# Second layer of a routed mixture: the late tile table made in three pieces, and a drain on GpSimd in the loop

**Profiler page.** How to read it: one execution, slowest core, us unless ns; L and a number is a source line. 1 busy time by engine, 2 the same in 40 slices (tenths; PEclk the granted TensorE clock), 3 DMA queues, 4 the chain that set the end, 5 groups by cost and what they waited for, 6 DMA issues and landing times.

```text
span 497.3 us, 11045 instructions
## 1 busy us (share of the span) xinstructions
PE 413.2 (83%) x2871; PEld 361.2 (73%) x2871; DVE 286.5 (58%) x1062; ACT 289.0 (58%) x728; POOL 233.9 (47%) x250
## 2 busy tenths in 40 slices
PE   2999999926499999999999501888998986999994
PEld 1566677926499999989999501666686735999994
DVE  6978363888534444434444324465688566566763
ACT  3584656794166666666666302113564675888883
POOL 2005500037534444545445177777767572555553
PEclk9999899765589999999999855798899978999999
DMA  6920000004012222222223122122149433333320
GB/s 202 290 94 1 0 1 1 2 0 171 22 51 65 64 68 66 68 63 65 64 70 61 50 53 54 48 53 54 53 148 340 149 131 117 105 110 94 104 76 12
DMA packets 44804, 40.25 MB, mean 81 GB/s; under 512 B 7637, under 2 KB 39642, under 8 KB 44512
## 3 DMA queue, kind: packets, MB, share of 16 engines
q1 hardware_dynamic: 37664, 24.57, 16.8%
q0 software_dynamic: 7104, 15.26, 11.4%
HBM read 25.51 MB, written 14.75 MB: 81 GB/s over the span
## 4 chain that ended last, share of the span: by engine, by line
PE 69%; DVE 11%; DMA 6%; issue 5%; POOL 4%; ACT 3%; POOLq 0%; DVEq 0%; ACTq 0%
PE bank L856 18%; PE bank L849 18%; PE bank L826 11%; PE bank L683 6%; DMA xg<-rows,src 4%; PE bank L840 3%; PE bank L761 3%; PE bank L727 3%; POOL xd L590 3%; DVE stats L1268 2%; PE bank L695 2%; PE bank L740 2%; POOL xpad_lo L620 1%; PE bank L712 1%; PE bank L784 1%
## 5 line engine op out<-in xcount | busy, mean ns | idle before, releaser
L849 PE MATMUL bank<-xgT,hidden 128*128 128x128 f32 x880 | 119.1, 279 | 4.6 <-issue 3.2
L856 PE MATMUL bank<-ws,hidden 128*128 128x128 f32 x880 | 117.9, 277 | 0.8 <-issue 0.8
L849 PEld LDWEIGHTS bank<-xgT,hidden 128*128 128x128 f32 x880 | 109.6, 196 | 5.3 <-issue 3.9
L856 PEld LDWEIGHTS bank<-ws,hidden 128*128 128x128 f32 x880 | 107.7, 193 | 1.8 <-issue 0.8
L629 POOL DMA_INDIRECT xg<-rows,src x71 | 68.5, 965 | 76.8 <-PE bank L840 48.9
L590 POOL DMA_INDIRECT xd<-by_slot,pos_i x64 | 61.8, 965 | 28.6 <-issue 18.6
L1635 DVE TENSOR_SCALAR y<-bank,wt 128x128 f32<-128x128 f32 x71 | 25.0, 351 | 81.4 <-PE bank L856 81.4
L1123 ACT ACTIVATE hidden<-bank 128x512 f32<-128x512 f32 x71 | 42.4, 597 | 44.4 <-PE bank L849 44.4
L636 POOL DMA_INDIRECT result<-xd,to x39 | 38.4, 984 | 41.5 <-DVE to L1647 26.7
L1118 ACT ACTIVATE hidden<-bank,b_cols 128x128 f32<-128x128 f32 x156 | 44.6, 368 | 16.6 <-PE bank L849 16.6
L1618 DVE COPY ws<-w 128x512 f32 x110 | 49.8, 453 | 0.6 <-issue 0.6
(11 more groups left out here) (214 smaller groups left out, 740.8 us busy)
## 6 DMA issues: line engine op xcount, KB each, us to landing
w<-in_L_ffn_W SPq DMA_DIRECT2D x16, 512.0 KB, 6.1
ws<-sorted_rows SPq DMA_DIRECT2D x39, 129.0 KB, 2.1
by_slot<-y SPq DMA_DIRECT2D x71, 64.0 KB
rows<-xd SPq DMA_DIRECT2D x2, 1040.0 KB, 5.0
X<-in_x SPq DMA_DIRECT2D x8, 256.0 KB, 5.7
sorted_rows<-void SPq DMA_DIRECT2D x9, 129.0 KB, 3.2
xg<-rows,src POOLq DMA_INDIRECT x71, 2.7
xd<-by_slot,pos_i POOLq DMA_INDIRECT x64, 2.5
```

The lines of the kernel that those rows point to most:

```text
L849: ins = pe.matmul(to_, w1_tile[t.r][:, k * P:(k + 1) * P], xgT[t.r][:, :], start=True, stop=True)
L856: ins = pe.matmul(p_y[t.r][:, 0:P], hT[t.r][:, k * P:(k + 1) * P], w2_tile[t.r][:, k, :], start=(k == 0), stop=(k == FC - 1))
```

**Old kernel.**

| what | value |
| --- | --- |
| median of 3 runs | 497.79 us (494.68 to 500.39) |
| profiled execution, its own time | 499.05 us |
| span of the profiled execution | 497.3 us |
| mean granted TensorE clock | 0.898 |
| busy: PE / DVE / ACT / POOL | 83% / 58% / 58% / 47% |
| PE busy from 400 to 420 us, granted clock | 13.98 of 20.00 us, 0.83 |
| PE busy from 420 to 440 us, granted clock | 19.82 of 20.00 us, 0.92 |
| PE busy from 440 to 480 us, granted clock | 40.00 of 40.00 us, 1.00 |

**Computes.**

```python
def _L1_ffn_ref(x, Ws, bs, W1, b1, W2, b2):
    xt = x.reshape(-1, Dd)                      # 4096 x 128
    probs = jax.nn.softmax(xt @ Ws + bs, axis=-1)
    prob_max = jnp.max(probs, axis=-1)
    routes = jnp.argmax(probs, axis=-1)
    onehot = jax.nn.one_hot(routes, W1.shape[0], dtype=xt.dtype)
    def expert_ffn(w1, bb1, w2, bb2):           # 128 -> 512 -> 128
        h = jax.nn.gelu(xt @ w1 + bb1, approximate=False)
        return h @ w2 + bb2
    y = jax.vmap(expert_ffn)(W1, b1, W2, b2)
    out = jnp.einsum('te,etd->td', onehot, y)
    out = out * prob_max[:, None]
```

**Modification.**

`late_tiles()` is cut in three. The counts that it begins with (11 small operations) become `late_counts()`, called right behind `take_w` of tile 0, two steps earlier in VectorE's program. The first half of `tiles_from` (the experts of the tiles) stays behind `y` of tile 0, and the second half (the rows of the tiles) is put behind `y` of tile 1. Operations and results are the same. Apart from that GpSimd drains ahead of its waits for every tile of the loop with `u` 0; the loop has two rounds of eight tiles, so the drains stand before the scatters of tiles 16 and 24.

```diff
--- before.py
+++ after.py
@@ -630,6 +630,8 @@
                             out=xg[0][t.u][:, :], out_offset=None,
                             in_=rows, in_offset=bass.IndirectOffsetOnAxis(ap=src[t.u][:, 0:1], axis=0)).then_inc(xg_loaded[t.u], 16)
                     else:
+                        if t.u == 0 and not isinstance(t.i, int):
+                            pool.drain()
                         t.wait(pool, ym_ready)
                         t.wait(pool, to_ready, first(1))
                         pool.sem_inc(held[2], 1)
@@ -1375,17 +1377,19 @@
                 then(v.tensor_reduce(cnt[:, 4, :], cnt2[:, :, :], AX, ALU.add))
                 then(v.scalar_tensor_tensor(cnt[:, 3, :], cnt[:, 4, :], 1.0 / P, cnt[:, 1, :], ALU.mult, ALU.add))
 
-            def tiles_from(a, b, step_, first_row):
+            def tiles_from(a, b, step_, first_row, parts=(0, 1)):
 
                 m = b - a
                 tall = [P, m, E]
-                then(v.tensor_tensor(past[:, 0:m, :], slot_no[:, 0:m, None].to_broadcast(tall), cnt[:, 3:4, :].to_broadcast(tall), ALU.is_ge))
-                then(v.tensor_reduce(tab[:, 3, 0:m], past[:, 0:m, :], AX, ALU.add))
-                v.tensor_scalar(exp_tab[:, 1, a:b], tab[:, 3, 0:m], float(E - 1), None, ALU.min)
-                then(v.tensor_tensor(past[:, 0:m, :], past[:, 0:m, :], step_.to_broadcast(tall), ALU.mult))
-                then(v.tensor_reduce(tab[:, 0, 0:m], past[:, 0:m, :], AX, ALU.add))
-                then(v.scalar_tensor_tensor(tab[:, 1, 0:m], slot_no[:, 0:m], float(P), tab[:, 0, 0:m], ALU.mult, ALU.add))
-                v.tensor_scalar(row_tab[:, a:b], tab[:, 1, 0:m], first_row, float(E * CAP), ALU.add, ALU.min).then_inc(exp_tab_ready, 1)
+                if 0 in parts:
+                    then(v.tensor_tensor(past[:, 0:m, :], slot_no[:, 0:m, None].to_broadcast(tall), cnt[:, 3:4, :].to_broadcast(tall), ALU.is_ge))
+                    then(v.tensor_reduce(tab[:, 3, 0:m], past[:, 0:m, :], AX, ALU.add))
+                    v.tensor_scalar(exp_tab[:, 1, a:b], tab[:, 3, 0:m], float(E - 1), None, ALU.min)
+                if 1 in parts:
+                    then(v.tensor_tensor(past[:, 0:m, :], past[:, 0:m, :], step_.to_broadcast(tall), ALU.mult))
+                    then(v.tensor_reduce(tab[:, 0, 0:m], past[:, 0:m, :], AX, ALU.add))
+                    then(v.scalar_tensor_tensor(tab[:, 1, 0:m], slot_no[:, 0:m], float(P), tab[:, 0, 0:m], ALU.mult, ALU.add))
+                    v.tensor_scalar(row_tab[:, a:b], tab[:, 1, 0:m], first_row, float(E * CAP), ALU.add, ALU.min).then_inc(exp_tab_ready, 1)
 
             def early_tiles():
 
@@ -1401,7 +1405,7 @@
                 v.scalar_tensor_tensor(left_at[:, :], taken[:, :], float(P), region[:, 0, :], ALU.mult, ALU.add)
                 tiles_from(0, EARLY, cnt[:, 2:3, :], 0.0)
 
-            def late_tiles():
+            def late_counts():
 
 
                 then(v.tensor_tensor(cnt[:, 0, :], region[:, UNITS, :], region[:, 0, :], ALU.subtract))
@@ -1413,7 +1417,10 @@
                 v.tensor_tensor(starts[:, 0:E], left_at[:, :], cnt[:, 4, :], ALU.subtract)
                 then(v.tensor_scalar(starts[:, E:E + 1], cnt[:, 3, E - 1:E], -float(P), float(E * CAP), ALU.mult, ALU.add))
                 then(v.tensor_tensor(cnt[:, 2, :], starts[:, 1:E + 1], starts[:, 0:E], ALU.subtract))
-                tiles_from(EARLY, NTILE[1], cnt[:, 2:3, :], starts[:, 0:1])
+
+            def late_tiles(part):
+
+                tiles_from(EARLY, NTILE[1], cnt[:, 2:3, :], starts[:, 0:1], (part,))
 
             def weights():
 
@@ -1616,6 +1623,8 @@
                         t.wait(v, ym_done, RING)
                         at = bass.ds(v.snap(offsets[t.u], min_val=0, max_val=E - 1) * P, P)
                         v.tensor_copy(w2_tile[t.r], w2[:, :, at]).then_inc(w2_ready, 1)
+                        if l and isinstance(t.j, int) and t.j == 0:
+                            late_counts()
                     if part == "take_w1":
                         t.wait(v, h_done, RING)
                         at = bass.ds(v.snap(offsets[t.u], min_val=0, max_val=E - 1) * P, P)
@@ -1636,8 +1645,8 @@
                         else:
                             ins = v.scalar_tensor_tensor(y[1][t.u], p_y[t.r][:, 0:P], xg[1][t.u][:, P:P + 1], xg[1][t.u][:, ROW:], ALU.mult, ALU.add)
                         ins.then_inc(ym_ready, 1)
-                        if l and isinstance(t.j, int) and t.j == 0:
-                            late_tiles()
+                        if l and isinstance(t.j, int) and t.j < 2:
+                            late_tiles(t.j)
                     if part == "src":
                         t.wait_round(v, xg_loaded, 1)
                         v.tensor_copy(src[t.u][:, :], src_tab[:, bass.ds(t.j, 1)]).then_inc(src_ready, 1)
```

**Effect.** Change in run time: -1.3%.

The changed kernel takes 491.84 us (median of 6 runs, 488.64 to 494.14), the kernel before beside it 497.91 us (6 runs). The ratio is 0.9873, 95% interval 0.984 to 0.9907: 1.3% faster, or 6.3 us (4.6 to 8.0). The forecast was 493.6 us with a range of 490.5 to 497.5. It gave a change within 1% a chance of 0.56 and one of over 1% faster 0.38.

The account below looks back on a forecast made before the run. TensorE was taken to set the pace in the second mixture, one tile each 1.90 us. The stop's 4.8 us less 0.6 us remaining gave 4.2 us gained: 493.6 us, range 490.5 to 497.5.

Parts of the forecast that it names:

- the stop: Second mixture, tile 3: TensorE idles 3.21 us for weights behind VectorE's late table; 4.8 us with the slow matmuls.
- The pieces in VectorE's program: VectorE, second mixture: counts (2.2 us) fit a 2.78 us pause; table pieces 1.0 and 1.25 us; some 0.6 us stop left.
- The slow products behind the stop: TensorE's first eight-product group after idling at tile 3 takes 2.05 us, later ones 1.06; 1.56 us of the cost.
- The drains: GpSimd, in the loop: called the doubt; a short drain vanishes in about 0.6 us slack per tile.
- The strongest way to the other side: Each GpSimd drain takes 8 us, scatters 4 to 8 us late, kernel about 500 us; slower by over 1%: 0.06.

**Why the prediction was right on the stop and wrong on the drains.**

The prediction expected 4.2 us: 4.8 us for TensorE's stop and the slow products behind it, less 0.6 us that would remain of the stop. The measured 6.3 us (4.6 to 8.0) lie above that. The 491.84 us are inside the range of 490.5 to 497.5, but they hold a gain of about 1.4 us by the drains that the prediction had put at nothing.

**The main cause.** The kernel is faster because VectorE's late table no longer stands in one block of 4.42 us ahead of the weight copy that TensorE needs for tile 3 of the second mixture. TensorE's stop there, 3.21 us, became 0.62 us one tile later, and from the first group of the mixture to tile 4 it is 8.08 us instead of 12.22. With the three pieces alone and no drains the kernel took 492.15 us against 496.12 us (ratio 0.9937, 0.9902 to 0.9971). With the counts alone moved, TensorE stopped for 1.03 us and tile 4 came 8.54 us behind the first one instead of 12.22.

**The pieces in VectorE's program: right.** The prediction placed the 2.2 us of counts in a pause of 2.78 us (they took 409.25 to 411.41 and left 0.54 us), half a table of 1.0 us behind y of tile 0 (1.00 us) and about 0.6 us of stop at tile 4 (0.62 us). From the first group to tile 4 it expected a gain of 4.2 us; the two traces show 12.22 - 8.08 = 4.14 us.

**The slow products behind the stop: a real cost, but not in every execution.** The prediction counted 1.56 of its 4.8 us for them, from one trace. Windows of the timeline show the granted clock behind the stop in three traces that all have the stop. Columns: window, its length, busy us (and count) of TensorE, its weight loads, VectorE, ScalarE and GpSimd, granted clock, DMA share, GB/s. First the kernel before:

```profile
417.00:420.00 3.00, 0.00 (x0) 0.00 (x0) 2.73 (x13) 0.72 (x3) 0.00 (x0) 0.98 0.26 41
420.00:422.00 2.00, 1.82 (x8) 1.85 (x9) 1.94 (x9) 0.00 (x0) 0.00 (x0) 0.50 0.00 0
422.00:424.00 2.00, 2.00 (x15) 2.00 (x14) 0.26 (x3) 1.62 (x6) 0.98 (x1) 0.67 0.24 66
```

Then the kernel with the drains alone:

```profile
414.80:415.30 0.50, 0.44 (x4) 0.47 (x5) 0.49 (x2) 0.00 (x0) 0.00 (x0) 1.00 0.00 0
415.30:415.80 0.50, 0.50 (x6) 0.50 (x5) 0.45 (x3) 0.00 (x0) 0.00 (x0) 0.59 0.00 0
415.80:416.40 0.60, 0.60 (x4) 0.60 (x4) 0.60 (x4) 0.00 (x0) 0.00 (x0) 0.50 0.00 0
...
417.00:419.00 2.00, 2.00 (x12) 2.00 (x11) 0.63 (x3) 1.17 (x5) 0.00 (x0) 0.55 0.33 74
419.00:420.00 1.00, 1.00 (x11) 1.00 (x10) 0.58 (x3) 0.34 (x2) 0.55 (x1) 1.00 0.00 0
```

And the kernel before without its drain ahead of the mixture:

```profile
413.60:416.80 3.20, 0.02 (x1) 0.00 (x1) 2.92 (x13) 0.77 (x4) 0.39 (x1) 1.00 0.24 67
416.80:418.00 1.20, 1.17 (x10) 1.20 (x11) 1.14 (x5) 0.00 (x0) 0.00 (x0) 1.00 0.06 14
418.00:420.00 2.00, 2.00 (x20) 2.00 (x19) 1.75 (x8) 1.61 (x7) 0.98 (x1) 1.00 0.24 63
```

Behind 3.21 us without work the clock is at its lower level, 0.50 or 1.2 GHz, in the first. Behind 3.39 us it is still at 1.00, or 2.4 GHz, for the first half microsecond of work in the second, and then falls to 0.50. Behind the same 3.21 us it stays at 1.00 in the third. From tile 3 to tile 5 it is 5.36 us in the first (425.54 - 420.18), 5.49 us in the second (420.35 - 414.86) and 3.86 us in the third (420.69 - 416.83). The rows of TensorE's timeline, tile 5 with the drains alone, and tiles 3 to 5 without the drain ahead of the mixture:

```profile
420.35 1.06 PE L851 MATMUL bank<-xgT,hidden 128*128 128x128 f32 x8
```

```profile
416.83 1.13 PE L848 MATMUL bank<-xgT,hidden 128*128 128x128 f32 x8 [3.21 <-issue]
...
418.80 1.06 PE L848 MATMUL bank<-xgT,hidden 128*128 128x128 f32 x8
...
420.69 1.06 PE L848 MATMUL bank<-xgT,hidden 128*128 128x128 f32 x8
```

So the stop costs 3.2 to 3.4 us in all three, and the slow products 1.5 and 1.6 us more in two of them and nothing in the third. None of the three traces without a long stop (0.31 to 1.03 us) has slow products in this stretch. The Trainium skill (TensorE: Matmul & The Clock Gate, Part 1) says that the gate knows only these two levels and that the point of change shifts between runs of one kernel. The traces agree on the levels, 0.50 and 1.00 where a window lies clear of a change; the point of change differs between three kernels with the same instructions here, and none of them was traced twice. How often it falls here was not counted.

**The drains: wrong.** This is the step that failed. The prediction saw them only as a cost that GpSimd's slack of about 0.6 us a tile might hide, and put nothing for them in the sum. They hid, as expected: two pauses of 3.51 and 2.71 us on GpSimd, made up again by the seventh and the sixth scatter behind them, with TensorE busy for all of the 40 us around them. But they also bring about 1.4 us. When the kernel ends, GpSimd drains, and this takes 3.00 us with 15 indirect transfers since its last drain, 4.45 us with 39 and 10.41 us with 135: 0.06 us for each one more. SyncE has seen the last rows land 2.4 to 2.5 us behind the start of the last scatter in all of them, so all of the drain beyond that is bare span. A drain in the loop settles 16 and then 8 transfers while TensorE works, and leaves 15 for the end. With the drains alone the kernel took 494.04 us against 496.12 us (ratio 0.9975, 0.995 to 0.9999), and the tail behind the last scatter fell from 4.45 to 3.04 us. With the old drain ahead of the second mixture taken out it took 501.6 us (ratio 1.0148), and the tail grew to 10.4 us.

**The strongest way to the other side: it did not come, and its size was misread.** The prediction feared 8 us for each drain, from the gap of 8.82 us on GpSimd ahead of the second mixture. That gap was indeed a drain, but of 64 fetches and 32 row scatters. The drains in the loop have 16 and 8 to settle. Their rows measure 3.535 and 2.411 us. The price of one grows with the transfers ahead of it, and a gap beside its count of transfers would have hinted at that.

**What stays open.** The change measured 6.3 us (4.6 to 8.0); the traces locate 4.14 + 1.46 = 5.6 us, and the two parts of the change run alone add up to 3.1 + 1.2 = 4.3 us by their ratios and to 4.0 + 2.1 = 6.1 us by their medians, with intervals as wide as the rest. Whether an execution falls to the lower clock behind the stop moves its time by 1.5 us. Why it falls in one execution and not in another stays open.

**To carry to other kernels.**

A small serial calculation on an engine that does not set the pace costs nothing, until it stands ahead of an operation that the pacing engine needs. Then cut it, and put the pieces into pauses that the timeline shows. Look at the exit of the program as at any stage: compare when the last data have landed with when each engine's closing drain ends, and count GpSimd's indirect transfers since its last drain. An earlier drain, where GpSimd has slack, takes that work off the end; in the changed kernel only 489.6 - 489.3 = 0.3 us is left of it.

**What the runs showed of the hardware.**

- A drain on GpSimd takes time for each indirect transfer since the last one: at the program's exit 3.000, 4.445 and 10.409 us for 15, 39 and 135 of them, that is 0.060 to 0.062 us for each one more, and the same within 2 ns in two kernels with 15 and in three with 39. The transfers had landed before it ended: with 135 of them SyncE was through its wait for the last rows at 490.5 us, and the drain went on to 498.2. In the loop, with 16 and 8 of them, it took 3.535 and 2.411 us, which is 0.14 us for each between the two.
- The span of an indirect transfer in the timeline, 0.98 us, is not its landing: SyncE was through its wait for the last rows 2.4 to 2.5 us behind the start of the last scatter. The Trainium skill (Perfetto Trace Analysis, DMA Instruction — SWDGE (GPSIMD)) says that the profiler ends such an instruction when the descriptors are generated, not when the data have moved; these traces agree.
- The same stop of TensorE, 3.21 us, was followed by the lower clock in one trace (0.50), with 1.5 us of slow products, and by full clock in another (1.00), with none.
